# A gated linear attention in a decoder of six parts: head norms, gating and the splitting of decay rows move from VectorE to GpSimd

### Which function is being tuned?

```python
# x (4, 512, 128), H = 16 heads of D = 64
def _L1_attn_ref(x, Wq, Wk, Wv, Wg, Wa, ba, Wo, gn_w, gn_b):
    q = silu(x @ Wq); k = silu(x @ Wk); v = x @ Wv          # (b, H, s, D)
    log_alpha = -softplus(x @ Wa + ba)
    cum = cumsum(log_alpha, axis=1).transpose(0, 2, 1)
    decay = exp(where(causal, cum[:, :, :, None] - cum[:, :, None, :], -inf))
    attn = einsum('bhid,bhjd->bhij', q, k) * decay
    o = einsum('bhij,bhjd->bhid', attn, v).transpose(0, 2, 1, 3)
    mean = o.mean(axis=(1, 3)); var = o.var(axis=(1, 3))     # one per batch and head
    o = (o - mean) / sqrt(var + 1e-5) * gn_w + gn_b
    gate = sigmoid(x @ Wg)
    return (o * gate) @ Wo
...
x = _layernorm(x + _L1_attn_ref(x, ...))
```

### What was edited?

The copies of mean and variance behind the statistics are gone: they are written in place, two columns a pair. GpSimd takes over `d_gate`'s arithmetic (`gate`), the squares of the deviations (`deviation`), the gating (`plus_one` on the tanh tile, then `gated`, one product) for all groups of four pairs but the last, and the four operations that split the decay rows of batches 1 to 3 (`rows_of`), which ScalarE first copies out of PSUM (`d_rows`). Tanh tiles have four buffers more, ScalarE's affine step is parted over two rounds, the closing steps of the expert stage lie in other rounds, and the mask of the diagonal is computed from a constant instead of being loaded.

```diff
--- before.py
+++ after.py
@@ -71,9 +71,9 @@
 
 CONSTS = {"ident": (0, 128), "upto": (128, 256), "after": (256, 384), "block": (384, 512), "iota": (512, 520),
           "tri": (520, 584), "tile": (584, 584 + TILES0), "slot": (584 + TILES0, 584 + 2 * TILES0),
-          "sel": (662, 678), "mask": (678, 1190)}
-NCONSTS = 1190
-NKEPT = 662
+          "sel": (662, 678)}
+NCONSTS = 678
+NKEPT = NCONSTS
 
 
 def decoder(nc, T):
@@ -125,6 +125,7 @@
 
         gat = sb("gat", [P, 16 * XW])
         xb = gat[:, 0:NT * D]
+        thE = [gat[:, i * S:(i + 1) * S] for i in range(4)]
         oh = sb("oh", [P, NB * NT * 2 * E])
         rk = sb("rk", [P, NB * NT * 2])
         ef = sb("ef", [P, NB * NT * 2])
@@ -181,7 +182,6 @@
         (qTB,), a = carve(a, NPAIR * S)
         statB, a = carve(a, 16, 6)
         assert a <= WORK, a
-        masks_in = work[:, end_a + 8:end_a + 8 + NCONSTS - NKEPT]
 
         xgM, a = carve(0, XW, NX)
         wideM, a = carve(a, FT0 * P + FT0 + D, 2)
@@ -237,6 +237,15 @@
         Q, K, V_, GATE = range(4)
         D_SPLITS = [(V_, 0), (Q, 0), (K, 0), (GATE, 0), (V_, 1), (Q, 1), (K, 1), (GATE, 1)]
         SPLITS_AT = {0: (3,), 1: (4,), 2: (5, 6), 3: (7,)}
+        CLOSE_AT = {0: (1, 0), 1: (1, 1), 2: (1, 2), 6: (2, 0), 7: (2, 1), 8: (2, 2), 10: (3, 0), 11: (3, 1), 13: (3, 2)}
+        TURN_AT = {3: 1, 9: 2, 14: 3}
+
+        def th_buf(g):
+
+            if g < 12:
+                return thD[g % 8]
+            return (thE, thD[4:8], thD[0:4], thE, thD[4:8])[(g - 12) // 4][g % 4]
+
         ALPHA_AT = (4, 2, 2)
         SUMS_AT = (5, 4, 4)
         wqE, wkE, wvE, woE = (W0[:, i * 512:(i + 1) * 512] for i in range(4))
@@ -300,7 +309,7 @@
         y_ready, yT_ready, yt_ready = sem("y_ready"), sem("yT_ready"), sem("yt_ready")
         x_ready, xTp_ready, xT_ready = sem("x_ready"), sem("xTp_ready"), sem("xT_ready")
         dve_chain, act_chain, pool_chain = sem("dve_chain"), sem("act_chain"), sem("pool_chain")
-        dma_in = {k: sem("dma_" + k) for k in ("x0", "x", "small", "masks", "late", "woA",
+        dma_in = {k: sem("dma_" + k) for k in ("x0", "x", "small", "late", "woA",
                                                "A", "B", "D", "E", "zero", "wC", "wF", "out")}
         consts_ready = sem("consts_ready")
 
@@ -866,9 +875,9 @@
 
             def d_mean(k, i):
 
-                pe.wait_ge(sem("d_gs"), 2 * k + i + 1)
+                pe.wait_ge(sem("d_gv" if i else "d_gs"), k + 1)
                 out = take_next(pe, ("d_gn", 2 * k + i), sem("d_gr"), 2 * k + i + 1)
-                src = gnD[0][:, 4 * (k % 2):4 * (k % 2) + 4] if i == 0 else gnD[2][:, 0:4]
+                src = gnD[2][:, 0:4] if i else v3(gnD[0], 8)[:, 4 * (k % 2):4 * (k % 2) + 4, 0]
                 mm(out[:, 0:4], block, src, start=True, stop=True).then_inc(sem("d_gp"), 1)
 
             def phase_d():
@@ -910,8 +919,8 @@
                         d_mean((g - 7) // 4, 1)
                     if g >= 16:
                         tail(PD + b - 2, s + 8)
-                    if g in (3, 7, 11):
-                        turn_x(PC + g // 4 + 1)
+                    if g in TURN_AT:
+                        turn_x(PC + TURN_AT[g])
                     if g < 32:
                         if b:
                             tail(PD + b - 1, s)
@@ -1020,7 +1029,6 @@
             act.dma_start(cst[:, :], T["consts"][:, 0:NKEPT]).then_inc(dma_in["small"], 16)
             act.dma_start(cols[:, :], T["cols"]).then_inc(dma_in["small"], 16)
             act.dma_start(W0[:, 1024:2048], T["L0_attn_Wk"]).then_inc(dma_in["A"], 16)
-            act.dma_start(masks_in, T["consts"][:, NKEPT:NCONSTS]).then_inc(dma_in["masks"], 16)
             loaded(act, "small", DMA_COUNT["small"])
             a_norm_T(0)
 
@@ -1224,9 +1232,13 @@
                     A(tqD[i], src, ACT.Tanh, scale=0.5).then_inc(sem("d_tq"), 1)
                 else:
                     act.wait_ge(sem("d_gp_"), g + 1)
-                    if g >= 8:
+                    if 8 <= g < 12:
                         act.wait_ge(sem("d_og"), g - 7)
-                    A(thD[g % 8], src, ACT.Tanh, scale=0.5).then_inc(sem("d_th"), 1)
+                    elif g >= 16:
+                        act.wait_ge(sem("d_og"), g - 11)
+                    elif g == 12:
+                        act.wait_ge(sem("M_cb"), NB)
+                    A(th_buf(g), src, ACT.Tanh, scale=0.5).then_inc(sem("d_th"), 1)
 
             def d_o(g):
                 act.wait_ge(sem("d_pv"), g + 1)
@@ -1237,12 +1249,21 @@
                     act.wait_ge(y_ready, PB + 4)
                 A(o_slot(PD + g // 8, g % 8), bank[5][:, :], ACT.Copy).then_inc(sem("d_o"), 1)
 
-            def d_affine(k):
+            def d_rows(b):
+
+                act.wait_ge(sem("d_LT"), b + 1)
+                act.wait_ge(sem("d_lsel"), b)
+                A(lsel_b[b % 2][0:H, :], where["d_LT", b][0:H, :], ACT.Copy)
+                A(spl_r[0:H, :], where["d_LT", b][0:H, :], ACT.Copy).then_inc(sem("d_LTr"), 1)
+                act.wait_ge(sem("d_lcp"), b + 1)
+                A(lcD[b % 2], where["d_lc", b][:, 0:128], ACT.Copy).then_inc(sem("d_lcs"), 1)
+
+            def d_affine(k, pairs):
 
                 act.wait_ge(sem("d_AB"), k + 1)
                 act.wait_ge(sem("d_o"), 4 * k + 4)
                 b, p0 = k // 2, 4 * (k % 2)
-                for i in range(4):
+                for i in pairs:
                     o = o_slot(PD + b, p0 + i)
                     A(o, o, ACT.Identity, scale=gateD[k % 2][:, i:i + 1], bias=gateD[k % 2][:, 4 + i:5 + i])\
                         .then_inc(sem("d_on"), 1)
@@ -1268,11 +1289,13 @@
                     if 2 <= g < 34:
                         d_o(g - 2)
                     if s in (0, 4) and g >= 8:
-                        d_affine((g - 8) // 4)
+                        d_affine((g - 8) // 4, (0, 1))
+                    if s in (1, 5) and g >= 8:
+                        d_affine((g - 8) // 4, (2, 3))
                     if g >= 16:
                         tail(PD + b - 2, s + 8)
-                    if g in (3, 7, 11):
-                        keep_xT(PC + g // 4 + 1)
+                    if g in TURN_AT:
+                        keep_xT(PC + TURN_AT[g])
                     if g < 32:
                         if b:
                             tail(PD + b - 1, s)
@@ -1283,11 +1306,12 @@
                             if s == ALPHA_AT[b]:
                                 d_softplus(b + 1)
                             if s == SUMS_AT[b]:
+                                d_rows(b + 1)
                                 d_kdec(b + 1)
                             if s in (6, 7):
                                 d_v(b + 1, 0, 2 * s - 12)
                                 d_v(b + 1, 0, 2 * s - 11)
-                d_affine(7)
+                d_affine(7, (0, 1, 2, 3))
 
             cross(1)
             moe(2)
@@ -1407,11 +1431,12 @@
             ln_stats(x_all[:, 0:4, :])
             ln_apply(x_all[:, 0:4, :], v3(xn, NT)).then_inc(sem("a_xn"), 1)
             loaded(dve, "small", DMA_COUNT["small"])
-            loaded(dve, "masks")
             V.tensor_scalar(x_ext[:, :, D + 1], const("slot")[:, 0:NB * NT], 2.0, None, ALU.mult)
             V.tensor_copy(ident_b[:, :], ident)
-            V.tensor_copy(sel[:, :], const("sel", masks_in, NKEPT))
-            V.tensor_copy(mask[:, :], const("mask", masks_in, NKEPT)).then_inc(consts_ready, 1)
+            V.tensor_copy(sel[:, :], const("sel"))
+            for t in range(NT):
+                i = V.tensor_scalar(mask[:, t * P:(t + 1) * P], after, 1e30, None, ALU.mult)
+            i.then_inc(consts_ready, 1)
             NU = NB * UNITS
             for u in range(NU + 1):
                 b, s, g, j = u // UNITS, u % UNITS, u // 8, u % 8
@@ -1798,43 +1823,25 @@
                 dve.wait_ge(sem("d_pv"), g + 1)
                 V.bn_stats(gn6[:, 0:6], bank[5][:, :]).then_inc(sem("d_bs"), 1)
                 dve.wait_ge(sem("d_bs"), g + 1)
-                i = V.bn_aggr(gnD[6][:, 0:2], gn6[:, 0:6])
-                link(i)
-                k = g % 8
-                V.tensor_copy(gnD[0][:, k:k + 1], gnD[6][:, 0:1])
-                i = V.tensor_copy(gnD[1][:, k:k + 1], gnD[6][:, 1:2])
+                i = V.bn_aggr(v3(gnD[0], 8)[:, g % 8, :], gn6[:, 0:6])
                 if g % 4 == 3:
                     i.then_inc(sem("d_gs"), 1)
-                else:
-                    link(i)
 
             def d_spread(k):
 
                 dve.wait_ge(sem("d_gp"), 2 * k + 1)
-                dve.wait_ge(sem("d_gs"), 2 * k + 1)
-                V.tensor_copy(gnD[7][:, 0:4], where["d_gn", 2 * k][:, 0:4]).then_inc(sem("d_gr"), 1)
-                dve.wait_ge(sem("d_gr"), 2 * k + 1)
+                if k >= 2:
+                    dve.wait_ge(sem("d_AB"), k - 1)
                 r = slice(4 * (k % 2), 4 * (k % 2) + 4)
-                link(V.tensor_tensor(gnD[2][:, 0:4], gnD[0][:, r], gnD[7][:, 0:4], ALU.subtract))
```

(114 more changed lines are left out.)

### What does the profiler show before the change?

How to read it: one execution, slowest core, us unless ns; L and a number is a source line. 1 busy time by engine, 2 the same in 40 slices (tenths; PEclk the granted TensorE clock), 3 DMA queues, 4 the chain that set the end, 5 groups by cost and what they waited for, 6 DMA issues and landing times.

```text
span 1568.3 us, 22559 instructions
## 1 busy us (share of the span) xinstructions
PE 1279.3 (82%) x6903; PEld 738.9 (47%) x6934; DVE 829.3 (53%) x2634; ACT 835.9 (53%) x1893; POOL 493.3 (31%) x463
## 2 busy tenths in 40 slices
PE   5999999999999997987644967788888896796462
PEld 2434443443344335544424955566666664454251
DVE  3543453354444426467642337777676876557425
ACT  4777677677767734544312635565565653353121
POOL 2555455545545522221433531101011111122232
PEclk9999999999999999998776989999999998898677
DMA  7234322220000000000024841000000000000053
GB/s 212 56 73 87 60 56 55 55 78 1 1 1 1 1 1 0 1 1 1 14 94 135 247 136 41 1 2 1 1 1 1 1 1 28 1 1 7 26 150 94
DMA packets 77701, 67.56 MB, mean 43 GB/s; under 512 B 5040, under 2 KB 68656, under 8 KB 77328
## 3 DMA queue, kind: packets, MB, share of 16 engines
q1 hardware_dynamic: 73488, 57.69, 15.0%
q0 software_dynamic: 3520, 7.27, 1.3%
q10 hardware_dynamic: 576, 1.16, 0.2%
HBM read 37.69 MB, written 28.41 MB: 42 GB/s over the span
## 4 chain that ended last, share of the span: by engine, by line
PE 64%; DVE 17%; issue 8%; ACT 7%; SPq 2%; POOL 2%; DMA 1%; another core or an unknown queue 0%; ACTq 0%; POOLq 0%; DVEq 0%
PE bank L554 8%; PE bank L536 7%; PE bank L544 7%; PE bank L483 6%; PE bank L659 3%; PE bank L526 3%; PE bank L616 3%; PE bank L630 3%; PE bank L724 3%; PE bank L732 2%; PE bank L862 2%; PE bank L830 2%; PE bank L645 2%; DVE work L1396 2%; ACT work L1002 1%
## 5 line engine op out<-in xcount | busy, mean ns | idle before, releaser
L1935 POOL TENSOR_TENSOR work<-work 128x512 f32<-128x512 f32 x256 | 266.5, 1041 | 271.4 <-DVE work L1404 271.4
L1002 ACT ACTIVATE work<-bank,work 128x512 f32<-128x512 f32 x256 | 176.6, 690 | 116.6 <-DVE work L1396 116.6
L1396 DVE TENSOR_REDUCE work<-bank 128x1 f32<-128x512 f32 x256 | 176.6, 690 | 77.7 <-PE bank L536 77.3
L544 PEld LDWEIGHTS bank<-cst,work 128*128 128x128 f32 x1024 | 110.5, 140 | 163.8 <-issue 105.1
L544 PE MATMUL bank<-cst,work 128*128 128x128 f32 x1024 | 159.7, 283 | 6.3 <-ACT work L1010 6.1
L1404 DVE RECIPROCAL work<-work 128x1 f32<-128x1 f32 x256 | 41.9, 164 | 223.3 <-ACT work L1002 223.0
L1010 ACT ACTIVATE work<-bank 128x512 f32<-128x512 f32 x256 | 152.8, 597 | 0.5 <-PE bank L544 0.5
L536 PE MATMUL bank<-work 64*128 64x512 f32 x512 | 144.5, 641 | 3.4 <-ACT work L1002 3.4
L2013 POOL TENSOR_TENSOR work<-work 128x512 f32<-128x512 f32 x32 | 41.0, 1283 | 323.0 <-PE bank L862 287.0
L554 PE MATMUL bank<-work 128*64 128x512 f32 x512 | 137.4, 617 | 0.7 <-ACT work L1010 0.7
L1975 POOL TENSOR_TENSOR work<-work 128x1232 f32<-128x1232 f32 (+1 forms) x32 | 55.5, 1735 | 253.1 <-DVE work L1477 253.0
(11 more groups left out here) (241 smaller groups left out, 2429.8 us busy)
## 6 DMA issues: line engine op xcount, KB each, us to landing
xs<-gat SPq DMA_DIRECT2D x18, 1040.0 KB, 11.5
W<-in_w SPq DMA_DIRECT2D x30, 322.0 KB
W<-in_w SPq DMA_DIRECT2D x23, 193.0 KB
work<-xs SPq DMA_DIRECT2D x62, 65.0 KB
gat<-yt SPq DMA_DIRECT2D x12, 256.0 KB, 3.2
work<-in_w SPq DMA_DIRECT2D x9, 322.0 KB
W<-in_v SPq DMA_DIRECT2D x1, 2048.0 KB, 11.5
x_ext<-in_x SPq DMA_DIRECT2D x4, 256.0 KB, 8.7
```

What stands on the lines that cost most here:

```text
L544: m = nc.tensor.transpose(out[:, k * P:(k + 1) * P], pA[u % 5][:, k * P:(k + 1) * P], ident)
L1002: A(pA[u % 5], bank[u % 3][:, :], ACT.Exp, bias=nmax[:, u % 8:u % 8 + 1], accum_out=rsum[0][:, u % 8:u % 8 + 1]).then_inc(sem("a_e"), 1)
L1396: V.tensor_reduce(nmax[:, u % 8:u % 8 + 1], bank[u % 3][:, :], AX, ALU.max, negate=True)\
L1935: G.tensor_tensor(pA[u % 5], pA[u % 5], rsum[1][:, u % 8:u % 8 + 1].to_broadcast([P, S]), ALU.mult)\
```

### How long did it take before?

| what | before |
|---|---|
| median of 3 runs | 1558.55 us (1556.75 to 1560.39) |
| profiled execution | 1570.07 us, span 1568.3 us |
| TensorE busy | 1279.3 us, 82% |
| VectorE busy | 829.3 us, 53% |
| ScalarE busy | 835.9 us, 53% |
| GpSimd busy | 493.3 us, 31% |
| 1100 to 1150 us, inside phase D | TensorE 44.56, VectorE 34.99, ScalarE 27.64, GpSimd 5.09 us, granted clock 1.00 |

### What was predicted before the run?

Phase D's rounds were taken as bound by TensorE and VectorE together; 5 to 6 us a batch, about 21 us, plus 1 us at the start from the mask, were to bring 1559 us to 1537 us, range 1522 to 1551.

### Faster or slower?

The kernel needs nearly the same time, 0.17% less.

| what | before | after |
|---|---|---|
| median | 1559.34 us (20 runs) | 1556.68 us (20 runs) |
| ratio to before | | 0.9983, 95% interval 0.9977 to 0.9989 |
| profiled execution, span | 1568.3 us | 1556.0 us |

The kernel became 2.7 us faster, 0.17%; 22 us were forecast. The profiled execution of before took 1570.07 us, 10.7 more than the median, so the spans of the two profiles exaggerate the gain. Most of this excess lies ahead of phase D: its first statistics came at 980.8 us there, and at 971.2 and 972.4 us in two later runs with the same code up to that point.

The account below looks back on a forecast made before the run.

Parts of the forecast that it names:

- what the prediction had called no change: Whole kernel: a time within 0.2% of the kernel before, given a chance of 0.03.
- GpSimd's new work costs only its own time and slack: Phase D: GpSimd gets a 1.28 us product and a similar sum a round, plus a gate chain of 9 us.
- a round's slack: Phase D: GpSimd's gate chain, just under a round long, has a round's slack before ScalarE asks for it.
- The relief of VectorE: Phase D: some 16 us less VectorE work a batch, 60 us in all, giving about 21 us.
- 1 us from the mask: Start of the kernel: 1 us gained because the mask is no longer loaded.
- The batch of 89.8 us: Phase D, eight rounds between output projections: some 82 us without VectorE's extra work, so at most 7.5 us to gain.
- VectorE's work was never on the path: Rival posed with the experiments: VectorE's moved work was off the path, nothing to win; no chance given.
- all of the gating on the chain: Phase D, each batch: eight gating operations of 0.73 us on VectorE lie on the chain of waits, 2.6 us at a time.
- The gate chain on GpSimd: Phase D: 15 small operations on GpSimd at up to some 0.6 us each, an estimate, so 9 us a chain.
- The way to a slower kernel: Phase D: small GpSimd operations cost 1.28 us, ScalarE is held about 5 us in seven groups, 1572 us; slower overall 0.07.
- The plus-one, priced like the product: Phase D, GpSimd: a sum each round costing about the same as the product of 1.28 us.

Follow-up runs that it names:

- the well-timed kernel: Changed kernel, same operations on the same engines, GpSimd's wide operations started behind VectorE's state scans and gated products after the next round's q product: 1535.6 us.

### Why was the prediction right in its direction and wrong in its size?

The prediction was 1537 us, range 1522 to 1551, faster with a chance of 0.90. The kernel took 1556.7 us, against 1559.3 before: faster, but by 0.17%, inside what the prediction had called no change at a chance of 0.03, and outside its range.

**The main cause.** The wide operations that the change gave GpSimd (plus-one on the tanh tile and the gated product, 1.3 to 1.6 us each) read SBUF at the moment when VectorE runs operations that do not touch PSUM, and VectorE's operation is held until GpSimd's ends: a small one with two inputs in SBUF takes 1.2 us in place of 0.16. With the same operations on the same engines, only started behind VectorE's scans of the round and with the gated products behind the next round's q product, the kernel took 1535.6 us. So the collisions, with the stalls and lower clock of TensorE that follow from them, cost 21 us of the 24 that the change brings in this kernel. The gating carries most of it: narrowed to 4 of its 512 columns on GpSimd it leaves 1538.9 us, 17.8 less. The product of q, which was on GpSimd before, may account for the rest.

**The step that failed** is that GpSimd's new work costs only its own time and slack. The prediction set durations and a round's slack beside it, and found it harmless; it left out what it does to VectorE. The trace before hardly showed this cost, as GpSimd had one wide operation a round there: one subtraction of two SBUF tiles took 1.67 us beside it in place of 0.69. When two more idle products a round were put in the kernel before, from round 12 on, it took 1583.1 us, 23 us more; the same products behind the scans of the round cost nothing, 1557.8 us. The trace after shows it group by group: scans 504 ns where they were 352, closing sums 654 where they were 347, small norm operations 310 where they were 163.

The Trainium skill, in "SBUF — State Buffer", section "Who interferes with whom", says that VectorE's second SBUF input comes through a read interface that GpSimd's reads use too, that the shared pair is an exclusive lock, and that a VectorE instruction with at most one SBUF input does not contend with GpSimd outside VectorE's 2-port modes. By that rule, the trace agrees: 1.26, 1.19 and 1.19 us for operations of 0.16 with two inputs in SBUF, each ending with a GpSimd operation, and 683 ns unchanged for those with one input in PSUM. Beside the idle products some copies and tensor-scalar operations with a single input were held too; no run here shows in which mode these ran.

**The relief of VectorE** came out near the forecast as a total, and not as it was reasoned. The prediction took 60 us of VectorE's work away, expected 5 to 6 us from each batch, about 21 us, and 1 us from the mask. The kernel with the later start of GpSimd's work gained 24 us, and its VectorE was busy 48 us less. By stretches of phase D, from the traces:

| stretch, us | before | after | GpSimd's work started later |
|---|---|---|---|
| first statistics to first output projection | 134.7 | 125.9 | 119.0 |
| to the second | 89.8 | 94.0 | 88.7 |
| to the third | 85.7 | 85.8 | 80.8 |
| to the fourth | 48.2 | 50.2 | 49.5 |

The batch of 89.8 us, from which the forecast was worked out, became 1.1 us shorter even in the well-timed kernel, and 4.3 us longer in the changed one. The gain sits in the first stretch, and 10.7 of its 15.7 us in two rounds: rounds 3 and 4 went from 30.3 to 19.9 us in the changed kernel and to 19.5 or 19.6 in four variants of it. There the closing steps of the expert stage had been moved away and the row splitting taken off VectorE; which of the two did it was not tried apart, and the sum of the prediction had no term for the closing steps. So that the total of 24 us lies near the 22 of the forecast is in good part luck. In the changed kernel this first stretch is also all that keeps the direction right: it gained 8.8 us, and the other three lost 6.4.

That VectorE's work was never on the path is ruled out all the same: with the gating alone back on VectorE, 20 us of work, the kernel took 1546.6 us, 7.8 more than with the gating narrowed on GpSimd. The prediction had put all of the gating on the chain, 2.6 us at a time. The chain of waits of the kernel before has 2.6 us of gating at one group only. At the next five it has 0.8 us, as in this piece (start us, us, what), and over the stage 9.2 us:

```profile
1107.27 0.81 DVE OT L1845
```

**The gap grows on its way.** A norm chain stretched by 3.2 us made TensorE idle for 4.6 us, and then its granted clock stood at half, 1.2 GHz, for 4 us: the round took 14.5 us instead of 9.5. With GpSimd's work started later it took 9.0. What part of the 21 us is the clock was not measured apart.

**The gate chain on GpSimd** was priced at up to 0.6 us an operation. That was worked out from GpSimd's mean times at two widths, 1.28 us at 512 columns and 1.74 us in a group of 1232 columns and less. A line through the two leads to almost 1 us at 4 columns, not to 0.6, and the second mean mixes two widths. It takes 0.20 us, with starts 0.28 us apart, so about 4 us for 15 operations, less than half of the 9 us estimated. The round's slack that the prediction gave the chain is missing at the end of the stage. There the last two gate chains and the gated products between them lie on the chain of waits of the changed kernel, 11.5 us in all, and from the last statistics to ScalarE's affine step it took 10.6 us instead of 7.5. In the well-timed kernel it took 10.6 us too. These 3 us are a second term that the sum left out. The way to a slower kernel that the prediction named, a chain of 19 us that holds up ScalarE at each of seven groups, did not come about. The plus-one, priced like the product at 1.28 us, took 1.49 to 1.57.

**The mask.** The 1 us at the start is not to be seen: the first statistics of phase D came at 971.2 and 972.4 us in the two runs on top of the kernel before, which load the mask, and at 971.0 to 974.0 in the five traces of kernels that compute it.

**The gating** belonged on GpSimd only with the right timing: on VectorE, all else as changed, the kernel took 1546.6 us; on GpSimd as the change put it 1556.7; on GpSimd behind the scans 1535.6.

### What carries over to other kernels?

Before work moves from VectorE to GpSimd, look in the timeline at what VectorE runs while GpSimd's operations will run. If these read and write SBUF alone, above all with two inputs there, a wide GpSimd operation stops them for up to its whole length, and a chain of small ones pays once per wide operation it meets; start the GpSimd work behind a semaphore that VectorE raises when it turns to operations with an input in PSUM. A group whose mean rises though its code was not touched is the sign to look for, and idle operations put in the kernel before measure such a cost in one run. And compare stretch by stretch with the forecast: a total that agrees can hide that the gain came from another place.

### What did the runs show of the hardware?

- A VectorE operation of 128 x 4 with two inputs in SBUF took 1.19 to 1.26 us beside a GpSimd product of 128 x 512, and 0.16 us without. The wait is per operation: VectorE got one of them through for each GpSimd product.
- Some operations with one input, in SBUF, were held as well: beside the idle GpSimd products a tensor-scalar operation of 128 x 4 took up to 1.28 us in place of 0.17, and a copy of 16 x 512 up to 1.26 in place of 0.28. The statistics of 128 x 128, also with one input, stayed at 278 to 283 ns.
- Operations of 128 x 512 with one input in PSUM had means of 677 to 690 ns in every run, whatever GpSimd did.
- Four tensor-scalar operations of 128 x 128, one SBUF tile and two columns of scalars each, took 1.55 us together beside the plus-one of 1.48 us, and 1.12 without: slowed, not stopped until its end.
- Forty idle GpSimd products cost 23 us in one place of the round and nothing in another.
